# Attention scores as products of 32 rows, softmax over four blocks at a time

## The edit

q is written by ACT four times (`qm`), each time with all heads but every fourth zeroed, so that 32 rows (4 heads) by 128 columns (4 masks of 32 queries) are the weights of one product and 64 columns of plain keys stream; the key copies `kx` fall away. Eight blocks (half a sequence) are scored at once, 32 products, one bank for each group of four heads, which takes the banks `XT` and `EO` beside the two of `S`. Softmax, turn and split run over units of four blocks, four units in a sequence. The scan moves from ahead of the loop to between its second and third unit.

```diff
-        qT = sb("qT", [P, SEQ])
-        kT = sb("kT", [P, SEQ])
-        kx = sb("kx", [P, 4, HG, W + SEQ])
+        qm = sb("qm", [P, NBLK, 4, W])
...
-        smax = sb("smax", [P, 2, 8])
-        sc = sb("sc", [P, 2, 8 * W])
+        smax = sb("smax", [P, 2, UB * HG])
+        sc = sb("sc", [P, 2, 512])
         pS = sb("pS", [P, NBLK, HG, W])
-        pr = sb("pr", [P, 2, 8 * W])
+        pr = sb("pr", [P, 2, 512])
         pT = sb("pT", [P, NBLK, HG, 2, W])
         rden = sb("rden", [P, SEQ])
...
-        S = [bank("S0"), bank("S1")]
-        OV, XT, EO = bank("OV"), bank("XT"), bank("EO")
+        OV = bank("OV")
+        SX = ctx.enter_context(nc.psum_tensor("SX", [P, HG, 512], F32))
+        S = [SX[:, 0, :], SX[:, 1, :]]
+        XT, EO = SX[:, 2, :], SX[:, 3, :]
...
-            def split(b, c):
-                pool.wait_ge(dve_pT, NCH * b + c + 3)
-                if c == 0:
+            def split(b, u):
+                pool.wait_ge(dve_pT, NU * b + u + 1)
+                if u == 0:
                     pool.wait_ge(pe_pv, b + 1)
                     if b == 0:
                         pool.wait_ge(pe_place, 1)
-                k = slice(2 * c, 2 * c + 2)
+                k = slice(UB * u, UB * u + UB)
                 pool.tensor_tensor(pT[:, k, :, :, :].rearrange("p a g s q -> p (a g) s q"),
                                    pS[:, k, :, :].rearrange("p a g q -> p (a g) q").unsqueeze(2).to_broadcast(
-                                       [P, 2 * HG, 2, W]),
+                                       [P, UB * HG, 2, W]),
                                    const[:, C_MASK + W:C_MASK + 3 * W].rearrange("p (s q) -> p s q", s=2).unsqueeze(1
-                                       ).to_broadcast([P, 2 * HG, 2, W]), ALU.mult).then_inc(pool_pT, 1)
+                                       ).to_broadcast([P, UB * HG, 2, W]), ALU.mult).then_inc(pool_pT, 1)
...
-                act.activation(qT[:, :], GA[:, :], ACT.Identity, scale=float(DH) ** -0.5).then_inc(act_q, 1)
+                need(act, pe_scores, 2 * b)
+                for m in range(4):
+                    ins = act.activation(qm[:, :, m, :], GA[:, :].rearrange("p (j q) -> p j q", q=W), ACT.Identity,
+                                         scale=const[:, C_HEAD + m:C_HEAD + m + 1])
+                ins.then_inc(act_q, 1)
                 act.wait_ge(pe_k, b + 1)
-                act.wait_ge(dve_kx, b + 1)
-                need(act, act_kx, b)
-                act.activation(kT[:, :], GB[:, :], ACT.Identity).then_inc(act_k, 1)
+                act.activation(kT[:, W:], GB[:, :], ACT.Identity).then_inc(act_k, 1)
                 beside(0)
                 act.wait_ge(pe_drive, b + 1)
                 act.wait_ge(dve_scan, b + 1)
                 act.activation(drive[:, :], GC[:, :], ACT.Identity, bias=vec[:, V_BU:V_BU + 1]).then_inc(act_drive, 1)
-                act.wait_ge(act_k, b + 1)
-                act.wait_ge(pe_scores, NCH * b + NCH)
-                mine = spread(b)[1]
-                for i, (m, g) in enumerate(mine):
-                    ins = act.activation(kx[:, m, g, W:], kT[:, :], ACT.Identity,
-                                         scale=const[:, C_HEAD + 4 * g + m:C_HEAD + 4 * g + m + 1])
-                    if i == len(mine) - 3:
-                        beside(1)
-                ins.then_inc(act_kx, 1)
-                beside(2)
+                for n in range(1, 3):
+                    beside(n)
                 act.wait_ge(pe_gate, b + 2)
                 act.activation(gate[:, :], GB[:, :], ACT.Tanh, scale=0.5).then_inc(act_gate, 1)
                 beside(3)
                 warm(ACT.Exp, 2 * b)
-                for c in range(NCH):
-                    act.wait_ge(dve_sub, NCH * b + c + 3)
-
-                    act.wait_ge(dve_pT, NCH * b + c + 1)
-                    act.activation(pr[:, c % 2, :], sc[:, c % 2, :], ACT.Exp).then_inc(act_exp, 1)
+                for u in range(NU):
+                    act.wait_ge(dve_sub, NU * b + u + 1)
+                    need(act, dve_pT, NU * b + u - 1)
+                    act.activation(pr[:, u % 2, :], sc[:, u % 2, :], ACT.Exp).then_inc(act_exp, 1)
                 act.wait_ge(pe_y, b + 1)
...
+            def scores(b, h):
+                for j in range(h * NBLK // 2, (h + 1) * NBLK // 2):
+                    o = j % (NBLK // 2) * 2 * W
+                    for g in range(HG):
+                        r = slice(g * W, (g + 1) * W)
+                        last = mm(SX[:, g, o:o + 2 * W], qm[r, j, :, :].rearrange("p m q -> p (m q)"),
+                                  kT[r, j * W:(j + 2) * W], start=True, stop=True)
+                last.then_inc(pe_scores, 1)
 
             def attend(b, beside):
                 pe.wait_ge(xa_ready, b + 1)
@@ -798,48 +792,39 @@
                 for n in range(1, 4):
                     beside(n)
 
-                pe.wait_ge(dve_kx, b + 2)
-                pe.wait_ge(act_kx, b + 1)
-
-                if isinstance(b, int) and b == 0:
+                pe.wait_ge(act_q, b + 1)
+                pe.wait_ge(act_k, b + 1)
+                if b == 0:
                     pe.wait_ge(act_xn, NB - 1)
                     pe.wait_ge(wo_in, 16 * 5)
-                need(pe, act_he, he_before(b, 4))
-                for c in range(NCH + 3):
-                    if c < NCH:
-
-                        pe.wait_ge(dve_sub, NCH * b + c + 1)
-                        for k in range(2):
-                            j = 2 * c + k
-                            for m in range(4):
-                                last = mm(S[c % 2][m * W:(m + 1) * W, k * 256:(k + 1) * 256],
-                                          qT[:, j * W:(j + 1) * W], kx[:, m, :, j * W:(j + 2) * W],
-                                          start=True, stop=True)
-                        last.then_inc(pe_scores, 1)
-                    if c == 3:
-                        pe.wait_ge(dve_scan, b + 2)
-                        pe.wait_ge(dve_vx, b + 1)
-                        for t in range(TB):
-                            last = mm(GA[:, t * P:(t + 1) * P], states[:, t * P:(t + 1) * P], cw[:, :],
-                                      start=True, stop=True)
-                        last.then_inc(pe_y, 1)
-                        need(pe, dve_acc, b - 1)
-                    if c >= 3:
-                        n = c - 3
-                        if n == NCH - 1:
-                            pe.wait_ge(act_gate, b + 1)
-                            pe.wait_ge(dve_pT, NCH * b + NCH + 2)
-                            sums(GB, 1)
-                        pe.wait_ge(pool_pT, NCH * b + n + 1)
-                        if n:
-                            pv(2 * n - 1, False)
-                        last = pv(2 * n, n == 0)
-                        if n == NCH - 4:
-                            pe.wait_ge(act_drive, b + 1)
-                            sums(GC, 0)
+                    pe.wait_ge(oid_ready, 1)
+                need(pe, act_he, min(NT, steps_before(b, 4) - 1))
+                need(pe, act_xeT, min(NT, steps_before(b, 4)))
+                need(pe, dve_eo, min(NT, steps_before(b, 4) - 2))
+                scores(b, 0)
+                pe.wait_ge(dve_sub, NU * b + 2)
+                scores(b, 1)
+                pe.wait_ge(dve_scan, b + 2)
+                pe.wait_ge(dve_vx, b + 1)
+                for t in range(TB):
+                    last = mm(GA[:, t * P:(t + 1) * P], states[:, t * P:(t + 1) * P], cw[:, :], start=True, stop=True)
+                last.then_inc(pe_y, 1)
+                need(pe, dve_acc, b - 1)
+                for u in range(NU):
+                    if u == 1:
+                        pe.wait_ge(act_drive, b + 1)
+                        pe.wait_ge(dve_pT, NU * b + 2)
+                        sums(GC, 0)
+                    if u == 3:
+                        pe.wait_ge(act_gate, b + 1)
+                        pe.wait_ge(dve_pT, NU * b + 4)
+                        sums(GB, 1)
+                    pe.wait_ge(pool_pT, NU * b + u + 1)
+                    for kb in range(max(0, UB * u - 1), UB * u + UB - 1):
+                        pv(kb, kb == 0)
                 last = pv(NBLK - 1, False)
                 last.then_inc(pe_pv, 1)
-                pe.wait_ge(dve_sub, NCH * b + NCH + 2)
+                pe.wait_ge(dve_sub, NU * b + NU)
                 beside(4)
...
-                v.wait_ge(act_k, b + 1)
-                v.wait_ge(pe_scores, NCH * b + NCH)
-                beside(0)
-                for i, (m, g) in enumerate(spread(b)[0]):
-                    if i == 8:
-                        beside(1)
-                    ins = ts(kx[:, m, g, W:], kT[:, :], const[:, C_HEAD + 4 * g + m:C_HEAD + 4 * g + m + 1],
-                             None, ALU.mult)
-                ins.then_inc(dve_kx, 1)
-                beside(2)
-
-
+                for k in range(3):
+                    beside(k)
                 v.wait_ge(pe_pv, b + 1)
```

(93 more changed lines are left out.)

## The program it belongs to

```python
Kw, Vw = (win(Kb), win(Vb))      # the block before and the block itself: 64 keys
scores = jnp.einsum('bhncd,bhnkd->bhnck', Qb, Kw) / np.sqrt(Dh).astype(np.float32)
qi = jnp.arange(C)[:, None]
kk = jnp.arange(2 * C)[None, :]
band = (kk > qi) & (kk <= qi + C)
mask = jnp.where((jnp.arange(N) == 0)[:, None, None], band & (kk >= C), band)
scores = jnp.where(mask[None, None], scores, -jnp.inf)
p = jax.nn.softmax(scores, axis=-1)
o = jnp.einsum('bhnck,bhnkd->bhncd', p, Vw)
```

## Where the time went without the edit

| what | value |
|---|---|
| time, median of 3 runs | 280.46 us (279.69 to 280.76) |
| the profiled execution's own time | 280.87 us |
| its span | 279.0 us |
| granted TensorE clock, mean | 0.901 |
| PE busy | 202.9 us (73%) |
| DVE busy | 188.9 us (68%) |
| POOL busy | 157.7 us (57%) |
| ACT busy | 140.8 us (50%) |
| `kx` copies, DVE x39 and ACT x25 | 16.2 us and 16.2 us |
| scores, PE x512 instructions | 36.1 us |
| split `pT<-pS`, POOL x32 | 40.6 us |

### Its profile

How to read it: one execution, slowest core, us unless ns; L and a number is a source line. 1 busy time by engine, 2 the same in 40 slices (tenths; PEclk the granted TensorE clock), 3 DMA queues, 4 the chain that set the end, 5 groups by cost and what they waited for, 6 DMA issues and landing times.

```text
span 279.0 us, 6019 instructions
## 1 busy us (share of the span) xinstructions
PE 202.9 (73%) x2151; PEld 151.5 (54%) x2151; DVE 188.9 (68%) x519; ACT 140.8 (50%) x349; POOL 157.7 (57%) x145
## 2 busy tenths in 40 slices
PE   0047602796799998677999988789999969687700
PEld 0033301353799877337699784376988834345600
DVE  3995899987265158896622379976224499776994
ACT  1057560127657789224647793256478932448200
POOL 1530053876468778876656777866451438940550
PEclk9998955597599999997999999979999999799975
DMA  7637002930149997400656976006575009100005
GB/s 209 190 105 196 0 0 90 332 149 5 29 142 276 374 304 209 148 2 12 186 168 180 299 216 195 4 12 197 131 203 183 28 21 271 33 2 1 0 0 150
DMA packets 23023, 36.65 MB, mean 131 GB/s; under 512 B 2833, under 2 KB 16402, under 8 KB 22994
## 3 DMA queue, kind: packets, MB, share of 16 engines
q1 hardware_dynamic: 20498, 31.15, 36.1%
q0 software_dynamic: 2496, 5.12, 6.5%
HBM read 30.56 MB, written 5.70 MB: 130 GB/s over the span
## 4 chain that ended last, share of the span: by engine, by line
PE 40%; DVE 34%; POOL 8%; issue 8%; ACT 4%; DMA 4%; SPq 1%; DVEq 0%; POOLq 0%; ACTq 0%
PE S L905 10%; PE EO L916 10%; DVE smax L1119 4%; DVE sc L1124 4%; DVE S L1117 3%; DVE pS L1130 3%; POOL expert_rows L505 3%; PE OV L888 3%; DVE pT L1044 2%; POOL xg L498 2%; DMA pk<-in_pk 2%; PE GA L881 2%; POOL pT L466 2%; PE S L815 2%; PE GB L881 2%
## 5 line engine op out<-in xcount | busy, mean ns | idle before, releaser
L505 POOL DMA_INDIRECT expert_rows<-eo,oid x39 | 43.8, 1123 | 34.5 <-DVE eo L1195 28.4
L498 POOL DMA_INDIRECT xg<-token_rows,gid x39 | 41.3, 1060 | 22.0 <-PE XT L897 10.0
L669 ACT ACTIVATE heT<-S,pk 128x128 f32<-128x128 f32 x156 | 44.7, 376 | 10.7 <-PE S L905 10.2
L466 POOL TENSOR_TENSOR pT<-pS,const 128x512 f32<-128x512 f32 x32 | 40.6, 1276 | 11.0 <-DVE pS L1130 10.9
L1195 DVE TENSOR_TENSOR eo<-EO,pk 128x128 f32<-128x128 f32 x39 | 11.3, 290 | 50.9 <-PE EO L916 46.3
L815 PE MATMUL S<-kx,qT 128*32 128x256 f32 x512 | 36.1, 412 | 11.9 <-DVE sc L1124 6.6
L905 PE MATMUL S<-xeT,pk 128*128 128x128 f32 x312 | 44.6, 289 | 0.0
L916 PE MATMUL EO<-pk,heT 128*128 128x128 f32 x312 | 42.9, 282 | 0.7 <-DVE eo L1195 0.7
L905 PEld LDWEIGHTS S<-xeT,pk 128*128 128x128 f32 x312 | 41.1, 205 | 1.6 <-issue 1.4
L636 ACT ACTIVATE pr<-sc 128x256 f32<-128x256 f32 x32 | 13.4, 418 | 55.1 <-DVE sc L1124 55.1
L916 PEld LDWEIGHTS EO<-pk,heT 128*128 128x128 f32 x312 | 39.5, 198 | 1.1 <-ACT heT L669 0.6
(11 more groups left out here) (188 smaller groups left out, 354.3 us busy)
## 6 DMA issues: line engine op xcount, KB each, us to landing
pk<-in_pk SPq DMA_DIRECT2D x39, 579.0 KB, 5.1
token_rows<-xhat SPq DMA_DIRECT2D x8, 256.0 KB, 3.6
pk<-expert_rows SPq DMA_DIRECT2D x8, 256.0 KB, 4.9
x<-in_x SPq DMA_DIRECT2D x4, 256.0 KB, 3.8
xg<-token_rows,gid POOLq DMA_INDIRECT x39, 4.8
expert_rows<-eo,oid POOLq DMA_INDIRECT x39, 4.6
m<-in_m SPq DMA_DIRECT2D x2, 256.0 KB, 3.6
out<-comb SPq DMA_DIRECT2D x2, 256.0 KB, 2.8
```

The costliest lines, as they stand in the source:

```text
L466: pool.tensor_tensor(pT[:, k, :, :, :].rearrange("p a g s q -> p (a g) s q"), pS[:, k, :, :].rearrange("p a g q -> p (a g) q").unsqueeze(2 ...
L498: pool.indirect_dma_start(xg[:, u, :], None, xh_d, bass.IndirectOffsetOnAxis(ap=gid[:, t:t + 1], axis=0)).then_inc(row_in[u], 16)
L505: pool.indirect_dma_start(es_d, bass.IndirectOffsetOnAxis(ap=oid[:, t:t + 1], axis=0), eo[:, u, :], None).then_inc(row_out[u], 16)
L669: ins = act.activation(heT[:, u, c * P:(c + 1) * P], S[u][:, c * P:(c + 1) * P], ACT.Gelu, bias=pk[:, b1 + c:b1 + c + 1])
```

## A guess before measuring

DVE was taken to pace the loop, POOL and PE to set its end. Sequence 0 +0.4, sequence 1 +2.2, sequences 2 and 3 +1.0 each: +4.6, less 0.6 for coarser handoffs, gives 284.5 us, range 278.5 to 291.

## On the chip

The kernel now needs 4.4% more time.

The changed kernel takes 292.99 us (median of 4 runs, 291.11 to 294.23) against 280.61 us for the kernel before on the same chip: ratio 1.0445, 95% interval 1.0403 to 1.0488. The profiled execution took 294.23 us with a span of 292.4 us, 13.4 us over the span before.

What follows compares the result with a forecast made beforehand.

Steps and rivals of the forecast that it cites:

- A half sequence of products: Ahead of DVE's first merge: 32 products, 64 instructions, 1.4 to 3.9 us, taken as 2.6, before DVE can start.
- An operation on 512 columns: DVE softmax in the loop: about 0.69 us once instead of two of 0.42, saving 2.4 us a sequence.
- the tail of POOL: End of each sequence: POOL's last two splits handle four blocks each, 5.0 us where 2.5 stood.
- a gain from the removed key copies: Sequence 0, ahead of the scores: 2.55 us of DVE copies removed, nearly paying for a slow second half; net +0.4 us.
- For sequence 1 the forecast was +2.2: Sequence 1: +1.2 start, -1.5 loop, +2.5 tail, +0.4 PV work, -0.4 relief from the removed key copies.
- the start +1.2: Sequence 1: DVE starts 1.2 us later, waiting 2.6 us for half a sequence's scores where it waited 1.4.
- the loop -1.5: Sequence 1, DVE's loop: 1.5 us shorter, with larger softmax operations saving 2.4 us and the 1.2 us scan moved inside.
- the tail with PV +2.9: End of sequence 1: +2.5 us from POOL's last splits and +0.4 us of PV work after a longer wait.
- the scan covers the second half's products: Inside the loop: the 1.2 us scan on DVE runs while PE makes the second half's products; no wait was charged.
- Sequences 2 and 3 start on DVE's work, not on the scores: Start of sequences 2 and 3: DVE's own work, not the score products, sets it, so each grows only 1.0 us.
- 0.6 us of gain: Outside the four sequences' terms: coarser handoffs elsewhere take 0.6 us off the sum.

## Looking back

### Why the prediction was wrong

**Main cause.** The new scoring lays each unit of blocks over all four free PSUM banks, which are also the banks of the expert steps, and half a sequence fills them. PE and DVE then work in turns: DVE waits 14.6 us for score products where it waited 2.1, and PE stands still 17.6 us until DVE has read the banks, where it was 6.6. With the old products and the same units of four blocks, two banks to a unit, the kernel took 279.71 us; with the new products it takes 292.99 us, and 295.25 with pairs. With seven eighths of the new products left out in all but the very first half, every wait kept, it took 278.67 us. So the loss is the time of the products standing in the open, with the low clock that the idle gaps bring, and not the larger units: with the old products those change the time by -1.3 us.

Against the kernel with old products and units of four, DVE's loop from the first merge to the last turn is 2.7 us longer in each sequence, 10.9 of the 13.3 us between the two kernels. Of the 2.7 us, 1.2 is the scan: it used to run while PE made the first products, and now DVE waits there and scans later. The other 1.5 is the wait for the second half. The turns are those that the kernel's waits ask for; no run shows what would happen if PE wrote the columns of one unit while DVE reads the other in the same banks.

**Direction, and the terms of the sum.** A slower kernel was forecast (284.5 us), and 292.99 us lies above the range of 278.5 to 291. A half sequence of products was put at 1.4 to 3.9 us, taken as 2.6; it took 2.01 us at full clock and 3.69 at half. An operation on 512 columns was put at 0.69 us (measured 0.69), the tail of POOL at 5.0 us (4.66, with 5.2 from the last turn to the end of PV). For sequence 0 a gain from the removed key copies that nearly pays for the rest was forecast (+0.4); from projections to the first PV read it measured 43.6 before and 43.7 after. For sequence 1 the forecast was +2.2, and from the first product to the first PV read it grew by 2.6. Its parts, forecast and measured: the start +1.2 and +0.7, the loop -1.5 and -0.7, the tail with PV +2.9 and +2.6. The forecast's own numbers for the loop, 2.4 us saved by larger operations and 1.2 us for the scan, give -1.2 and not -1.5.

**The step that failed, and cost most: that the scan covers the second half's products, at no cost.** The cover is 2.3 us, and the products took 3.69 us, since they ran at a granted clock of 0.50 after 4.4 us of idle PE. DVE waited 1.49 us in each of the four sequences, 6.0 us in all, against a loss of 4.0 us that was forecast for everything. At full clock the products would have been covered (2.01 us). The forecast took one rate for both halves and asked what an engine does in its gap for the waits alone, not for the clock. The loop was to shrink by 1.5 us in sequence 1; over all four sequences it came out at 54.8 us against 54.9 before. With the second halves left out but for one block the kernel took 283.26 us.

**The second step that failed: "Sequences 2 and 3 start on DVE's work, not on the scores: +1.0 each."** In the changed kernel they start on the scores: DVE waited 3.26 us and 2.22 us for them ahead of its first merge. The stretches from the first product to the first PV read grew by 4.6 and 2.0 us, and the scores themselves started 0.5 and 1.7 us later after the projections. Of the growth 2.3 us is the tail and 0.6 the loop, in each; the start grew by 1.7 us in sequence 2 and shrank by 0.9 in sequence 3, where DVE's own work used to hold the first merge back by 3.0 us. The forecast also overlooked that the scores now take the bank of the expert steps' output, which DVE reads behind its 2.29 us expansion of v: PE waited 5.5 us in three sequences for that read. Moving the read ahead of the expansion, alone, brought 288.37 us, 4.6 less. In sequence 2 the first half ran partly at the lower clock besides and took 3.07 us.

**Between the loops nothing but 0.6 us of gain was expected.** They cost 2.6 us by the spans. The scores started 2.7 us later in sequences 1 to 3, by the wait just named. As much again is behind the last loop, 2.7 us, where the MLP's first two products took 1.91 us each at the half rate instead of 1.02. The gain from the freed DVE and ACT came only where PE had waited for them: 1.4 us ahead of the scores of sequence 0, and 1.8 us behind its loop, in part by a higher clock. In the stretches behind the loops of sequences 1 and 2 PE was busy throughout, before as after (25.53 and 22.75 us, then 25.21 and 23.40), so the other engines' relief changed nothing there.

**What the bank layout comes from.** By the Trainium skill ("TensorEngine Tiling (Array Packing)", "Gotcha 1: PSUM Pressure") row tiles that work at the same time have to write different banks. The 64 instructions of a half came 31 ns apart in the traces (2.01 us); whether that pace comes from row groups working side by side, and whether a bank per row group is required, no run here shows. The same layout is what makes a unit occupy all four banks. Whether the new products with fewer banks per unit would be worth it was not tried.

### What to carry to other kernels

A faster form of the products can cost more than it saves if it removes the second buffer (here PE's time for them halved at equal clock, and the kernel lost 12.4 us): before costing a new product form, count the banks that one unit occupies and ask whether PE can still fill one set while DVE reads the other. If work that used to run under the products is moved to cover something else, count it where it now stands. Banks shared with a neighbouring stage bring that stage's reads into the new chain; look at where those reads stand in their engine's order, and move them ahead of long work. And price a burst on PE at the clock that the gap ahead of it leaves (3.69 us here, not 2.01), not at the clock of the old, denser schedule.

### What the runs showed of the hardware

Score products with 32 rows, 128 weight columns and 64 streaming columns, cycling over four row groups, cost 31 ns an instruction at the full clock and 58 ns at the half (64 in 2.01 and in 3.69 us); their weight loads kept the same pace (64 in 1.91 us). The old products, 32 weight columns and 256 streaming, cost 60 ns (32 in 1.93 us). A half sequence takes 64 instructions of either, so the new form halves PE's time for the scores at equal clock. Here that gain was off the path: with the old products in units of four DVE waited for them 0.8 us in all. A burst of 64 such instructions after 4.4 us of idle PE ran at a granted clock of 0.50 in all four sequences. With PE kept busy in the gap the same burst ran at 1.00 in all four. A DVE softmax operation on 512 columns took 0.69 us where two on 256 took 0.42 us each.
